# A two-layer graph network on one core: the last chunk of per-step decays is stored by the first edge pass, and that pass's head issues its loads in another order

## Chip, core and metric

The kernel runs on one core of a Trainium2 chip. The metric is device time in microseconds (us). The core has five instruction streams that the profile names PE (TensorE), DVE (VectorE), ACT (ScalarE), POOL (GpSimd) and SP (SyncE, which here only issues DMAs); SPq, ACTq and POOLq are their DMA issues.

## What is computed

Layer 0 is edge attention with hyperbolic distances, layer 1 a second edge attention; each ends in a node stage. The change touches the decays of layer 0, which scale every logit (106250 edges, 8 heads):

```python
dec_in = jnp.concatenate([edge_time[:, None], et], axis=-1)
decay_raw = jnp.tanh(jax.nn.relu(dec_in @ Wd1 + bd1) @ Wd2 + bd2)
decay = jnp.exp(decay_scale[None, :] * decay_raw)
euclid = euclid * decay
...
hyp = -hyp_beta[None, :] * man_dist * decay
logits = alpha * euclid + (1.0 - alpha) * hyp
seg_max = jax.ops.segment_max(logits, dst, num_segments=n)
ex = jnp.exp(logits - seg_max[dst])
agg = jax.ops.segment_sum(v_src * attn[..., None], dst, num_segments=n)
```

## The kernel before, in words

Edges are sorted by destination and cut into 831 tiles of 128; nodes into 53 blocks of 120 (padded to 54). A *step* is one (tile, block) pair: 896 steps in all, of which 883 are real. Four steps make a *quad* (221 quads), sixteen steps a *group* (56 groups).

The program is a sequence of blocks, each with one instruction list per engine, written out by hand; between two blocks all five engines meet at a barrier. No engine begins the next block before the last one is through.

**The front** (`front`, with `prepare`, `edge_rows` and `tables0`) projects all nodes into the table `d_table0`, builds the schedule, and computes the decays by tile (`d_tile_decay`). The passes want them by step, so they are reordered in C = 7 chunks of 128 steps: POOL gathers a chunk by an indirect DMA into one of two SBUF buffers `by_step` (L732; the semaphore is `decays_in`), and SP stores it to `d_decay` (`store_steps`, L697). Chunks 0 to 5 are stored between the table stores (L703); chunk 6 after the last of these. Then SP waits for everything it has stored (L714 to L717), and the block ends.

**The first pass** (`edges0`) runs over the quads. POOL gathers the source rows of a quad from `d_table0` by four indirect DMAs (L1132, 128 rows of 384 values each) into a ring of 12 quads (`rows`, which lies in the same SBUF tensor `pair` as the `by_step` buffers); from quad 12 on it waits for `sums`, which PE raises when a quad is used up. SP loads node numbers for two quads at a time (`load_node`, L1085, two DMAs: 240 KB and 16 KB), gates and decays for a group (`load_group`, L1073 and L1075), and half of the edge features of a quad (`load_feat`, L1094, two DMAs of 16 KB, each with a register read ahead of it); ACT loads the other half.

The pass's *head* is what comes before the loop over quads. On SP, in this order: wait for a zeroed weight tile (`ready`, from DVE), four weight loads (L1108), group 0, the four *link rows* (`link_loads`, L2189 to L2192: small tables that say which groups share a destination), four stores of zeros (L1113), node numbers of quads 0 to 3 (two `load_node`), features of quads 0 to 4 (five `load_feat`). On DVE, in this order: five small instructions (L1144 to L1148), `link_gates`, which waits for all four link rows (L2201 to L2206), the one-hots of quads 0 and 1, which wait for the node numbers (L1159), 66 small instructions for the later join (L1279), then the loop, whose first instruction is L1185. PE needs features, one-hots and rows for a quad; within the loop its time product for quad c+1 (L1353) waits until DVE has used that of quad c (L1185).

Of the kernel before, what the change touches and what calls it, by code (L numbers as in the profile page):

```python
# [26 lines left out]
P = 128  # L27
D = 128
# [3 lines left out]
QS = 4  # L32
GROUPS = 4
BIG = 1e30
H0, H1 = 8, 4
# [13 lines left out]
R0 = 3 * D + H0  # L49
LQ0, RQ0, LAG0, NQN = 4, 12, 7, 2  # L50
# [41 lines left out]
def bc(ap, axis, n):  # L92

    a = ap.unsqueeze(axis)
    shape = list(a.shape)
    shape[axis] = n
    return a.broadcast_to(shape)
# [125 lines left out]
def stage(nc, ctx, prefix, retired=None):  # L223
    def sb(name, shape, dt=F32):
        return ctx.enter_context(nc.sbuf_tensor(f"{prefix}_{name}", shape, dt))

    def pb(name, shape, dt=F32):
        return ctx.enter_context(nc.psum_tensor(f"{prefix}_{name}", shape, dt))

    def sem(name):  # L230
        s = ctx.enter_context(nc.semaphore(f"{prefix}_{name}"))
        if retired is not None:
            retired.append(s.num)
        return s

    return sb, pb, sem
# [373 lines left out]
def tables0(nc, k, ctx):  # L610

    io, sz = k.io, k.sz
    NBP, T = sz.nbp, sz.tiles
    NGR = sz.tile_groups
    C = sz.steps // P
# [3 lines left out]
    sb, pb, sem = stage(nc, ctx, "tab", k.retired)  # L619
# [2 lines left out]
    xall = cut([BN, NBP, D])  # L622
    NX = NBP // 3
    by_step = [part_cut([P, H0 * P]) for part_cut in (Carve(k.pair, NBP * D), Carve(k.pair, NBP * D + H0 * P))]
    xsq = cut([BN, NX, D])
    w2 = cut([P, 2, 32])
    xt = [cut([P, BN]) for u in range(XT)]
# [23 lines left out]
    step_out = [sem(f"step_out{u}") for u in range(2)]  # L651
# [40 lines left out]
    def on_sync(sp, join_tables):  # L692
        sp.dma_start(qm[BN:P, :, :], bc(k.d_typerows, 1, NBP)).then_inc(type_rows_in, 16)

        def store_steps(c):
            sp.wait_ge(k.decays_in[c % 2], 16 * (c // 2 + 1))
            sp.dma_start(k.d_decay[c * P:(c + 1) * P, :], by_step[c % 2]).then_inc(step_out[c % 2], 16)  # L697

        join_tables(sp)
        stored = 0  # L700
        for b in range(NBP):
            sp.wait_ge(row_made, b + 1)
            sp.dma_start(k.d_table0.rearrange("(n y) c -> n (y c)", y=2)[b * BN:(b + 1) * BN, :],  # L703
                         kmv[b % KT][:, :, :, :].rearrange("p y a d -> p (y a d)")).then_inc(row_out[b % KT], 16)
            if b + XT < NBP:
                load_x(sp, b + XT)
            while stored < C - 1 and stored * (P // TG) + 12 <= group_of(b):
                store_steps(stored)
                stored += 1
        while stored < C:  # L710
            store_steps(stored)
            stored += 1
        for u in range(KT):
            sp.wait_ge(row_out[u], 16 * ((NBP + KT - 1 - u) // KT))  # L714
        for u in range(2):
            sp.wait_ge(step_out[u], 16 * ((C + 1 - u) // 2))
        sp.wait_ge(type_rows_in, 16)  # L717

    def first_gpsimd(pl):
# [279 lines left out]
def edges0(nc, k):  # L999

    io, sz = k.io, k.sz
    NBP, S, T = sz.nbp, sz.steps, sz.tiles
    W = W0
    NQUAD = S // QS
    GS = LQ0 * QS
    BQ = 1
    with ExitStack() as ctx:
        sb, pb, sem = stage(nc, ctx, "e0", k.retired)
# [35 lines left out]
        back, spread, scaled, sums, evicted, added = (sem(m) for m in (  # L1044
            "back", "spread", "scaled", "sums", "evicted", "added"))
        vec, signs, distanced = sem("vec"), sem("signs"), sem("distanced")

        def live(i, c):
            return i is not None or 0 <= c < sz.quads

        def group(i, c, per=1, plus=0):
            v = c // LQ0 * per + plus
            return v if i is None else i * (RQ0 // LQ0 * per) + v
# [9 lines left out]
        with nc.Block() as block:  # L1063
            @block.sync
            def _(sp):
                tiles = {}

                def load_group(i, c):
                    u = c // LQ0 % 3
                    g = group(i, c)  # L1070
                    if i is not None or c >= 3 * LQ0:
                        sp.wait_ge(maxed, group(i, c, 1, -2))
                    sp.dma_start(gate[u][:, :], k.d_gate[bass.ds(g * GS, GS), :].unsqueeze(0).broadcast_to([H0, GS, P + 1]))\  # L1073
                        .then_inc(group_in[u], 16)
                    sp.dma_start(decay[u][:, :], k.d_decay[bass.ds(g * GS, GS), :].rearrange("t (h e) -> h t e", h=H0))\  # L1075
                        .then_inc(group_in[u], 16)

                def load_node(i, c):
                    u = c // NQN % 3
                    if i is not None or c >= 3 * NQN:  # L1080
                        sp.wait_ge(oht_built, nth0(i, c - 2 * NQN))
                    g = c // NQN if i is None else i * (RQ0 // NQN) + c // NQN
                    for d, a, b in ((k.d_node, 0, BN), (k.d_type2, BN, P)):
                        rows_of = d.rearrange("(g s) e -> g (s e)", s=NQN * QS)[bass.ds(g, 1), :]
                        sp.dma_start(node[u][a:b, :], rows_of.broadcast_to([b - a, NQN * QS * P])).then_inc(node_in[u], 16)  # L1085

                def load_feat(i, c):
                    if c % 4 == 1 or c == 0:
                        tiles["of"] = load_steps(nc, k, ET.SP, 0, nth0(i, c, QS), 4 if c else 1)
                    if i is not None or c >= 6:  # L1090
                        sp.wait_ge(times, nth0(i, c - 5))
                    for t in range(2):
                        j = (c - 1) % 4 * QS + t if c else t
                        sp.dma_start(feat[c % 6][t * TE_ROWS:(t + 1) * TE_ROWS, :],  # L1094
                                     io["edge_attr"][bass.ds(tiles["of"][j], 1), :, :].rearrange("a r e -> (a r) e"))\
                            .then_inc(feat_in[c % 6], 16)

                def emit(i, c):
                    if c % NQN == 0 and live(i, c + 4):
                        load_node(i, c + 4)  # L1100
                    if c % LQ0 == 0 and live(i, c + LQ0):
                        load_group(i, c + LQ0)
                    if live(i, c + 5):
                        load_feat(i, c + 5)

                sp.wait_ge(ready, 1)
                for t in range(QS):
                    sp.dma_start(wbd[t * TE_ROWS:(t + 1) * TE_ROWS, t, :], io["L0_gnn_Wt"]).then_inc(weights_in, 16)  # L1108
                load_group(None, 0)
                link_loads(nc, k, sp, LQ0 * QS)  # L1110
                for d, w in ((k.d_bound0, W0), (k.d_bound1, W1)):
                    for c0, c1 in ((0, P - 24), (P - 24, w)):
                        sp.dma_start(d[sz.quads * QS:S, :, c0:c1].rearrange("s k w -> (s k) w"),  # L1113
                                     k.iden[0:2 * (S - sz.quads * QS), 24:24 + c1 - c0]).then_inc(zeroed, 16)
                for c in range(0, 4, NQN):
                    load_node(None, c)
                for c in range(5):
                    load_feat(None, c)
                whole(emit)
                sp.wait_ge(zeroed, 64)  # L1120
                chunks = sz.quads // BQ
                for u in range(3):
                    sp.wait_ge(bound_out[u], 16 * ((chunks - u + 2) // 3))

            @block.gpsimd
            def _(pl):
                def gather(i, c):
                    if i is not None or c >= RQ0:
                        pl.wait_ge(sums, nth0(i, c - RQ0 + 1, 2))
                    apart(pl, k.passed)  # L1130
                    for t in range(QS):
                        nc.gpsimd.indirect_dma_start(  # L1132
                            rows[:, c % RQ0 * QS + t, 0:3 * D], None, k.d_table0,
                            bass.IndirectOffsetOnAxis(ap=k.index0[:, c * QS + t:c * QS + t + 1], axis=0))\
                            .then_inc(rows_in[c % RQ0], 16)

                for c in range(sz.quads):
                    gather(None, c)

            @block.vector  # L1140
# [1044 lines left out]
def link_loads(nc, k, sp, LS):  # L2185

    NG, E = k.sz.steps // LS, 2 * LS
    ids = k.d_ent[0].rearrange("(g t) k -> g (t k)", t=LS)
    sp.dma_start(k.link_id[0:NG, 0:E], ids).then_inc(k.links_in, 16)  # L2189
    sp.dma_start(k.link_id[0:NG - 1, E:E + 1], ids[1:NG, 0:1], allow_slow_non_contiguous=True).then_inc(k.links_in, 16)  # L2190
    sp.dma_start(k.link_id[NG - 1:NG, E:E + 1], ids[0:1, 0:1]).then_inc(k.links_in, 16)
    sp.dma_start(k.link_pen[0:NG, 0:E], k.d_ent[1].rearrange("(g t) k -> g (t k)", t=LS)).then_inc(k.links_in, 16)  # L2192
# [552 lines left out]
```

## Time and profile before

| what | us |
|---|---|
| median of 3 runs | 2901.94 |
| the three runs | 2895.34, 2901.94, 2903.29 |
| the profiled execution, its own time | 2894.41 |
| span of the profiled execution, first to last instruction | 2892.6 |
| front | 0 to 260 |
| first pass (`edges0`) | 260 to 1413 |
| first join and node stage | 1413 to 1688 |
| second pass (`edges1`) | 1688 to 2773 |
| second join and node stage | 2773 to 2892.6 |

Since blocks meet at barriers, the stages add up, and a change in one is read from that stage: what ends last there. The chain of waits that the page follows back from the last instruction covers only the last node stage (2% of the span) and says nothing on the stages here. The rows of the timeline are "start, duration, engine, line, operation, output <- inputs, count"; a bracket at the end says how long the engine had been idle and what released it. A DMA's row shows its issue; when its data has landed is a row of its own.

### The profile page before, as it was taken

How to read it: one execution, taken by the hardware profiler on the slowest of the kernel's cores; microseconds unless marked ns; L12 is line 12 of the kernel's file. 1: busy time of each engine (PE TensorE's matmuls, PEld its weight loads, DVE VectorE, ACT ScalarE, POOL GpSimd, SP SyncE). 2: the span in 40 equal slices, each digit the busy share in tenths (PEclk: the TensorE clock that was granted, in tenths of full speed). 3: DMA queues.
4: the chain of work that ended last, by engine and by line, in shares of the span. 5: the costliest groups of instructions: out<-in, count | busy, mean ns of one | idle time of the engine just before them, and what ended most of it. 6: DMA issues, size and time to landing. Idle time of an engine off the chain costs nothing. (4 is left out here: it accounts for less than half of the span.)

```text
span 2892.6 us, 51954 instructions
## 1 busy us (share of the span) xinstructions
PE 2340.6 (81%) x12186; PEld 1777.8 (61%) x12186; DVE 2359.7 (82%) x5937; ACT 1601.5 (55%) x5264; POOL 1773.9 (61%) x1861
## 2 busy tenths in 40 slices
PE   4885999999999999999779947777777777777756
PEld 1342777777777777777535536666666666666655
DVE  7654899999999999999778847777777788777868
ACT  2552555555555555555547665555656566655547
POOL 2003777777777777777320047777777777777645
PEclk9876999999999999999689979888989999888869
DMA  6677777767777777776201143444343433343241
GB/s 120 135 235 215 209 204 202 205 202 207 205 203 205 204 207 205 203 205 195 75 10 35 35 90 86 86 87 87 86 87 86 87 86 83 76 87 86 63 68 45
DMA packets 252890, 383.11 MB, mean 132 GB/s; under 512 B 70470, under 2 KB 169328, under 8 KB 248882
## 3 DMA queue, kind: packets, MB, share of 16 engines
q0 software_dynamic: 84736, 236.04, 31.3%
q1 hardware_dynamic: 124994, 99.12, 12.9%
q10 hardware_dynamic: 42864, 44.64, 6.7%
q8 instruction: 108, 1.77, 0.3%
q14 instruction: 188, 1.54, 0.2%
HBM read 339.13 MB, written 40.46 MB: 131 GB/s over the span
## 5 line engine op out<-in xcount | busy, mean ns | idle before, releaser
L1937 POOL DMA_INDIRECT pair<-d_table,pair x831 | 791.6, 953 | 461.2 <-issue 248.7
L1132 POOL DMA_INDIRECT pair<-d_table,index x884 | 841.6, 952 | 276.4 <-issue 257.4
L1363 PE MATMUL e_p_x<-big,e_oht 128*128 x1768 | 454.7, 380 | 0.0
L2167 PE MATMUL e_p_r<-pair,e_oh 128*122 128x132 f32 x1768 | 295.9, 315 | 118.1 <-ACT pair L2092 84.6
L1363 PEld LDWEIGHTS e_p_x<-big,e_oht 128*128 128x128 f32 x1768 | 336.8, 190 | 46.1
L2072 ACT COPY pair<-pair 128x132 f32 x884 | 199.8, 297 | 295.8 <-SPq L1924 176.2
L2141 PE MATMUL e_p_x<-pair,iden 128*128 128x264 f32 x884 | 313.9, 441 | 46.0 <-ACT pair L2072 31.0
L1309 ACT COPY e_bound<-e_p_r 122x272 f32<-122x272 f32 x442 | 164.4, 384 | 325.5 <-PE e_p_r L1387 297.0
L1996 DVE TENSOR_TENSOR big<-big,pair 120x132 f32 x884 | 210.0, 291 | 162.8 <-ACT pair L2092 141.0
L2167 PEld LDWEIGHTS e_p_r<-pair,e_oh 128*122 128x122 f32 x1768 | 248.2, 209 | 151.0 <-issue 71.5
L2143 PEld LDWEIGHTS e_p_x<-big,e_oht 128*128 128x128 f32 x1768 | 305.7, 215 | 40.8
L1353 PE MATMUL e_p_t<-e_wbd,e_feat 128*128 128x512 f32 x442 | 241.1, 627 | 91.2 <-DVE pair L1185 59.0
L1317 ACT ACTIVATE e_p_x<-e_p_x 128x128 f32<-128x128 f32 x884 | 234.2, 265 | 143.2 <-DVE pair L1190 141.0
L2143 PE MATMUL e_p_x<-big,e_oht 128*128 x1768 | 303.3, 299 | 0.0
L1173 DVE TENSOR_TENSOR big<-big,e_bound 120x136 f32 x884 | 256.9, 291 | 16.6 <-DVE e_lg L1238 13.5
L1361 PE MATMUL e_p_x<-pair,iden 128*128 128x256 f32 x884 | 264.0, 380 | 0.0
L1387 PE MATMUL e_p_r<-pair,e_oh 128*122 128x136 f32 x1768 | 257.2, 290 | 4.9 <-DVE pair L1214 4.9
L1387 PEld LDWEIGHTS e_p_r<-pair,e_oh 128*122 128x122 f32 x1768 | 226.8, 191 | 34.8 <-DVE pair L1214 30.8
L1361 PEld LDWEIGHTS e_p_x<-pair,iden 128*128 128x128 f32 x884 | 168.8, 191 | 118.4 <-issue 106.8
L2053 ACT ACTIVATE e_oht<-e_node,e_unpart 128x512 f32<-128x512 bf16 x221 | 159.6, 722 | 87.6 <-ACT pair L2092 41.7
L2141 PEld LDWEIGHTS e_p_x<-pair,iden 128*128 128x128 f32 x884 | 155.3, 218 | 58.3 <-issue 50.7
L1963 DVE SCALAR_TENSOR_TENSOR e_prod<-e_p_x,e_att 128x512 f32<-128x512 f32 x221 | 152.8, 691 | 45.6 <-PE e_p_x L2143 22.3
(401 smaller groups left out, 4323.4 us busy)
## 6 DMA issues: line engine op xcount, KB each, us to landing
e_node<-d_node ACTq DMA_DIRECT2D x28, 960.0 KB
e_node<-d_node SPq DMA_DIRECT2D x111, 240.0 KB
d_table<-pair SPq DMA_DIRECT2D x54, 360.0 KB, 4.1
pair<-d_table,index POOLq DMA_INDIRECT x884
pair<-d_table,pair POOLq DMA_INDIRECT x831
e_feat<-in_edge_attr ACTq DMA_DIRECT2D x442, 16.0 KB
e_feat<-in_edge_attr SPq DMA_DIRECT2D x442, 16.0 KB
e_gate<-d_gate SPq DMA_DIRECT2D x56, 64.5 KB
```

Source lines behind the costliest of these rows:

```text
L1132: nc.gpsimd.indirect_dma_start(rows[:, c % RQ0 * QS + t, 0:3 * D], None, k.d_table0, bass.IndirectOffsetOnAxis(ap=k.index0[:, c * QS + t:c ...
L1173: v.did(V.tensor_tensor(to, to, bound[a // BQ % 3][0:BN, a % BQ * QS + t, :].unsqueeze(1), ALU.add) ._wait_ge(vec, count["added"]))
L1317: last = A.activation(p_x[c % 2][:, t, D:2 * D], p_x[c % 2][:, t, D:2 * D], ACT.Square, accum_out=d2[c // LQ0 % 3][:, c % LQ0 * QS + t:c % ...
L1353: M(p_t[:, :, :].rearrange("p t d -> p (t d)"), feat[c % 6][:, :], wbd[:, :, :].rearrange("p t d -> p (t d)"), start=True, stop=True).then ...
L1361: M(x[:, 2 * h:2 * h + 2, D:2 * D], k.iden[:, :], rows[:, r + 2 * h:r + 2 * h + 2, D:2 * D], start=True, stop=True)
L1363: last = M(x[:, t, :], oht[c % 3][:, t * P:(t + 1) * P], qm[:, bass.ds(of[t], 1), :], start=False, stop=True, skip_group_check=True)
L1387: last = M(p_r[h][0:R_LAST + 1, t - 2 * h, 0:W], oh[w % 2][:, t, :], rows[:, w % RQ0 * QS + t, 2 * D:R0], start=True, stop=True)
L1937: nc.gpsimd.indirect_dma_start(tiles[:, q % RT * QS + t, :], None, k.d_table1, bass.IndirectOffsetOnAxis(ap=index1[:, q * QS + t:q * QS + ...
L1996: v.did(V.tensor_tensor(to, to, bound[a // BQ1 % 2][0:BN, a % BQ1 * QS + t, :].unsqueeze(1), ALU.add) ._wait_ge(vec, v.base + (v.n - 1)))
L2141: M(x[:, 2 * h:2 * h + 2, 0:W], k.iden[:, :], rows[:, r + 2 * h:r + 2 * h + 2, :], start=True, stop=False)
L2143: last = M(x[:, t, 0:W], oht[c % 4][:, t * P:(t + 1) * P], xd[:, bass.ds(held["blocks"][(c - 1) % 4 * QS + t if c else t], 1), :], start=F ...
L2167: last = M(p_r[h][0:R_LAST + 1, t - 2 * h, 0:W], oh[w % 2][:, t, :], rows[:, w % RQ * QS + t, :], start=True, stop=True)
```

## The change

Three edits.

- The front no longer stores chunk 6, and waits for one store less. POOL's gather of that chunk into `by_step[0]` stays where it was; nothing in the front waits for it to land.
- SP stores the chunk in the pass's head, after group 0: it waits for the gather (`decays_in`) and raises `last_stored`. Two later steps wait for `last_stored`: POOL ahead of the gathers of quad 4, the first ring slot that overlaps the buffer (`held_slot` is 6912 // 1568 = 4), and SP ahead of the load of group 48, the first that reads the chunk.
- The order of SP's head: node numbers of quads 0 and 1 and features of quads 0 to 2 come ahead of group 0; then the store; then node numbers of quads 2 and 3 and features of quads 3 and 4; link rows and zeros come last.

```diff
+    k.last_decays = by_step[(C - 1) % 2]
+    k.held_slot = (NBP * D + (C - 1) % 2 * H0 * P) // (QS * R0)
...
-        while stored < C:
+        while stored < C - 1:
             store_steps(stored)
             stored += 1
...
-            sp.wait_ge(step_out[u], 16 * ((C + 1 - u) // 2))
+            sp.wait_ge(step_out[u], 16 * ((C - u) // 2))
...
                 def load_group(i, c):
                     u = c // LQ0 % 3
                     g = group(i, c)
+                    if g == chunk * P // GS:
+                        sp.wait_ge(last_stored, 16)
...
+                load_node(None, 0)
+                for c in range(3):
+                    load_feat(None, c)
                 load_group(None, 0)
+                sp.wait_ge(k.decays_in[chunk % 2], 16 * (chunk // 2 + 1))
+                sp.dma_start(k.d_decay[chunk * P:(chunk + 1) * P, :], k.last_decays).then_inc(last_stored, 16)
+                load_node(None, NQN)
+                for c in range(3, 5):
+                    load_feat(None, c)
                 link_loads(nc, k, sp, LQ0 * QS)
...
-                for c in range(0, 4, NQN):
-                    load_node(None, c)
-                for c in range(5):
-                    load_feat(None, c)
                 whole(emit)
...
                 for c in range(sz.quads):
+                    if c == k.held_slot:
+                        pl.wait_ge(last_stored, 16)
                     gather(None, c)
```

The order of instructions shows where SP's work stands. On SP, from the last table stores of the front to the link rows of the head, before (the two branches are the barrier between the blocks):

```order
L703 DMA d_table<-pair 120x768 [waits tab_row_made] x3
L697 DMA d_decay<-pair 128x1024 [waits decays_in0]
L943 UNCONDITIONAL_BRANCH [waits tab_step_out0,tab_step_out1,tab_row_out3,tab_type_rows_in,tab_row_out2,er_out,tab_row_out1,tab_row_out0]
L1064 UNCONDITIONAL_BRANCH [waits barrier_Pool_Activation_PE_DVE_SP_release]
L1108 DMA e_wbd<-in_L_gnn_Wt 32x128 [waits e0_ready]
L1108 DMA e_wbd<-in_L_gnn_Wt 32x128 x3
L1073 DMA e_gate<-d_gate 128x1x129
L1075 DMA e_decay<-d_decay 128x1x128
L2189 DMA link_id<-d_ent 56x32
L2190 DMA link_id<-d_ent 55x1
L2191 DMA link_id<-d_ent 1x1
L2192 DMA link_pen<-d_ent 56x32
```

The same engine and place now, in two pieces (the second begins after the features of quads 0 to 2; lines 1079 and 1081 are group 0, 1091 and 1100 node numbers and features, 2201 to 2204 the link rows):

```order
L705 DMA d_table<-pair 120x768 [waits tab_row_made] x3
L945 UNCONDITIONAL_BRANCH [waits tab_step_out0,tab_step_out1,tab_row_out3,tab_type_rows_in,tab_row_out2,er_out,tab_row_out1,tab_row_out0]
L1068 UNCONDITIONAL_BRANCH [waits barrier_Pool_Activation_PE_DVE_SP_release]
L1114 DMA e_wbd<-in_L_gnn_Wt 32x128 [waits e0_ready]
L1114 DMA e_wbd<-in_L_gnn_Wt 32x128 x3
L1091 DMA e_node<-d_node 120x1024
L1091 DMA e_node<-d_type 8x1024
```

```order
L1079 DMA e_gate<-d_gate 128x1x129
L1081 DMA e_decay<-d_decay 128x1x128
L1120 DMA d_decay<-pair 128x1024 [waits decays_in0]
L1091 DMA e_node<-d_node 120x1024
L1091 DMA e_node<-d_type 8x1024
L1100 ISA
L1100 DMA e_feat<-in_edge_attr 32x128
```

The store left the front, stands after the barrier, and all ten feature loads and four node loads moved ahead of the link rows. On POOL, from the barrier on, before:

```order
L943 UNCONDITIONAL_BRANCH
L1125 UNCONDITIONAL_BRANCH [waits barrier_Pool_Activation_PE_DVE_SP_gather]
L1132 DMA pair<-d_table,index 128x384 x48
L1132 DMA pair<-d_table,index 128x384 [waits e0_sums]
L1132 DMA pair<-d_table,index 128x384 x3
```

And now:

```order
L945 UNCONDITIONAL_BRANCH
L1135 UNCONDITIONAL_BRANCH [waits barrier_Pool_Activation_PE_DVE_SP_gather]
L1142 DMA pair<-d_table,index 128x384 x16
L1142 DMA pair<-d_table,index 128x384 [waits e0_last_stored]
L1142 DMA pair<-d_table,index 128x384 x31
L1142 DMA pair<-d_table,index 128x384 [waits e0_sums]
```

The seventeenth gather got a wait; the order of the gathers is the same. The instructions of DVE, PE and ACT stand in the same order as before.

## Rows read from the trace of the kernel before

**Rows 1.** Windows view: PE, PEld, DVE, ACT, POOL busy (count), clock, DMA share, GB/s

```profile
260.00:1413.00 1153.00, 1052.54 (x4974) 806.43 (x4974) 1071.89 (x2678) 604.54 (x2490) 841.60 (x884) 0.98 0.69 197
300.00:1340.00 1040.00, 975.54 (x4654) 746.88 (x4653) 987.18 (x2417) 564.49 (x2340) 787.76 (x828) 1.00 0.72 205
```

**Rows 2.** Views of lines L1132 and L1185: duration ns min/median/max, first and last start

```profile
L1132 POOL DMA_INDIRECT pair<-d_table,index x884: 942/946/1197, 261.4 to 1371.1; - x177
L1185 DVE TENSOR_TENSOR pair<-pair,e_p_t x221: 667/687/690, 286.0 to 1381.5; 128x512 f32<-128x512 f32 x111
```

**Rows 3.** Waits, 300 to 1340 us: who <- whom: us, times, longest

```profile
POOL pair L1132 <- PE e_p_r L1387: 11.3, 37, 0.3
```

**Rows 4.** Timeline of DVE: head of the first pass

```profile
260.92 0.48 DVE L1146 MEMSET e_wbd<- 128x512 f32 x1
...
269.30 0.18 DVE L2201 TENSOR_TENSOR link_cut<-link_id 56x32 f32<-56x32 f32 x1 [7.59 <-DMA link_pen<-d_ent]
...
272.21 0.88 DVE L1159 TENSOR_SCALAR e_oht<-e_node,part 128x512 f32<-128x512 bf16 x2 [1.88 <-DMA e_node<-d_type]
...
286.03 0.68 DVE L1185 TENSOR_TENSOR pair<-pair,e_p_t 128x512 f32<-128x512 f32 x1
```

**Rows 5.** Timeline of SP: the front's end and the pass's head

```profile
250.34 1.27 SPq L703 DMA_DIRECT2D d_table<-pair  x1
257.35 0.34 SPq L697 DMA_DIRECT2D d_decay<-pair  x1
261.43 1.72 SPq L1108 DMA_DIRECT2D e_wbd<-in_L_gnn_Wt  x4
...
265.82 0.31 SPq L2192 DMA_DIRECT2D link_pen<-d_ent  x1
...
267.83 0.36 SPq L1085 DMA_DIRECT2D e_node<-d_node  x1
...
268.94 0.30 SPq L1085 DMA_DIRECT2D e_node<-d_type  x1
```

**Rows 6.** Timeline of POOL around the barrier

```profile
253.12 0.94 POOL L732 DMA_INDIRECT pair<-d_tile_decay,pre_both_i  x1 [15.44 <-DMA d_tile_decay<-pair]
261.38 0.95 POOL L1132 DMA_INDIRECT pair<-d_table,index  x1 [7.33 <-POOLq L943]
```

**Rows 7.** Waits of SP's queue, 249 to 262 us

```profile
SPq L716 <- DMA d_decay<-pair: 2.3, 1, 2.3
```

**Rows 8.** Issues and us to landing: last table store; chunk 6's gather

```profile
d_table<-pair SPq DMA_DIRECT2D x1, 360.0 KB, 4.7
...
pair<-d_tile_decay,pre_both_i POOLq DMA_INDIRECT x1, 4.2
```

**Rows 9.** Narrow timeline of SP: first and last of ten feature loads

```profile
270.08 0.35 SPq L1094 DMA_DIRECT2D e_feat<-in_edge_attr  x1
...
276.09 0.32 SPq L1094 DMA_DIRECT2D e_feat<-in_edge_attr  x1
```

**Rows 10.** View of line L697 (seven chunk stores): issue ns, landing us

```profile
L697 SPq DMA_DIRECT2D d_decay<-pair x7: 342/765/965, 128.2 to 257.4; - x7
...
DMA to landing us min/median/max: 2.6/4.6/5.3
```

**Rows 11.** View of line L1085 (node numbers): issue ns min/median/max

```profile
L1085 SPq DMA_DIRECT2D e_node<-d_node x111: 316/456/1362, 267.8 to 1349.9; - x111
```

**Rows 12.** DMA queues, 270 to 272 us: packets, MB, share of 16 engines

```profile
q1 hardware_dynamic: 157, 0.27, 57.2%
q0 software_dynamic: 62, 0.20, 36.7%
```

**Rows 13.** Timeline of the second pass's head, SP, ACT and DVE

```profile
1689.17 0.37 ACTq L2037 DMA_DIRECT2D e_node<-d_node  x1
...
1690.96 0.31 SPq L2192 DMA_DIRECT2D link_pen<-d_ent  x1
...
1699.51 0.18 DVE L2201 TENSOR_TENSOR link_cut<-link_id 56x32 f32<-56x32 f32 x1 [1.82 <-DMA link_pen<-d_ent]
```

More of the change, by code:

```diff
@@ L1046, in edges0 @@
         vec, signs, distanced = sem("vec"), sem("signs"), sem("distanced")
+        last_stored = sem("last_stored")
+        chunk = math.ceil(S / P) - 1
         def live(i, c):
```

## The prediction, made before the changed kernel ran

> **What bounds the kernel now.** The stages lie end to end, so I read first the windows by stage, then inside the first pass. Its steady part has POOL's issues at 76% of the time, PE at 94% and DVE at 95% with the clock at 1.00, and the DMA engines at 72% [rows 1]. Three candidates, then: DVE and PE, which hand each quad to and fro, or POOL's gathers. The views of the two lines decide. POOL issues 884 gathers from 261.4 to 1371.1, 1.257 us each, so 5.03 us a quad; DVE begins its 221 quads from 286.0 to 1381.5, 4.98 us a quad [rows 2]. DVE is the faster of the two by a hair, yet it starts 24.6 us behind POOL's first gather, and at the end it still begins the last quad 9.5 us after the last gather was issued (1381.5 less 1371.1 + 0.95). In the waits of the steady part DVE and PE never wait for gathered rows, and POOL's wait for the ring is never longer than its usual 0.3 us [rows 3]. So the pass runs at DVE's pace from the moment DVE enters the loop, and POOL's start is not what counts.
>
> What lets DVE enter the loop is in its own timeline. It zeroes the weight tile at 260.92, then waits 7.59 us for the link rows, works 1.03 us on them, waits 1.88 us for the node numbers, starts the one-hots at 272.21, and comes to the loop at 286.03, after 13.82 us without another long wait [rows 4]. So the head is: barrier, link rows, node numbers, fixed DVE work.
>
> **The change, part by part.**
>
> *The front ends earlier.* SP issues chunk 6's store at 257.35 [rows 5]; POOL's last act of the front is that chunk's gather, issued from 253.12 to 254.06 [rows 6]. SP's wait for the store takes 2.3 us more [rows 7], so the front ends at 257.35 + 0.34 + 2.3 = 259.99. Without the store, the last thing that SP waits for is the last table store: issued at 250.34 [rows 5], landed 4.7 us later [rows 8], at 255.04, behind POOL's 254.06. Every engine enters the pass 259.99 - 255.04 = **4.95 us earlier**; SP's head begins at 256.48 instead of 261.43.
>
> *The link rows are issued later.* Before, the last of them goes out 4.39 us into SP's head (261.43 to 265.82) [rows 5]. Now these stand ahead of them as well: four node loads, 267.83 to 269.24 or 1.41 us [rows 5]; ten feature loads with their register reads, from 269.24 to 276.41 or 7.17 us [rows 5, 9]; and the store's issue, 0.34 to 0.97 us with a median of 0.77 [rows 10]. That is **9.35 us more**, so the last link row is issued at 256.48 + 4.39 + 9.35 = 270.2 instead of 265.82. A node load can also take 1.36 us to issue instead of 0.36 [rows 11]; two such would add 2.0. SP's own wait for `decays_in` costs nothing: the gather lands at 253.12 + 4.2 = 257.3 [rows 6, 8], and SP comes to it at about 265. Were that cover gone, the rest of the head behind it (two quads' node numbers and features, and the link rows) would be late by the same time.
>
> *The link rows land later after their issue.* Before, 3.48 us pass from the last issue to DVE's start on them (265.82 to 269.30) [rows 4, 5]. The new head has 512 KB of store and 256 KB of node numbers ahead of them in SP's queue. The store landed 2.6 to 5.3 us after its issue, 4.6 in the median [rows 10], so at about 269.6; the node numbers behind it move at the 0.27 MB in 2 us that SP's queue (q1) got beside the gathers [rows 12], 1.9 us, so to 271.5. A row issued at 270.2 finds some 1.3 us of bytes ahead. I take **1.0 us more**, 4.5 in all. The bounds: 2.6, the store that landed alone (0.9 less than now), and 8.55, the same link row in the second pass's head, where ACT had 960 KB of node numbers on the way (1690.96 to 1699.51) [rows 13], 5.1 more.
>
> In rows 12 SP's queue has 57% of the engines' time and POOL's 37%, both at work at once. The Trainium skill (DMA: Bandwidth & Descriptors, "Queues, rings and completion order") says that each DMA engine takes turns between the queues that have work, a packet at a time, and ("Issuing engines are not separate DMA queues") that transfers of all issuers run on the same 16 engines; this speaks against the move, as a store beside the gathers is not hidden but shares with them. By that rule SP's queue keeps about half here, against a third beside ACT's large load, and the sum stays near the one below; by the second pass's row taken alone it would be 4.1 us higher.
>
> *The wait for node numbers goes.* They are issued some 11 us ahead of the link rows now, so DVE's 1.88 us are saved [rows 4]. The DVE wait that is late next is the one for link rows itself.
>
> *What costs nothing.* POOL's wait ahead of quad 4: its seventeenth gather would come at 261.38 - 4.95 + 16 x 1.257 = 276.5 [rows 2, 6], while the store lands by 265 + 5.3 = 270.3, a margin of 6 us. Were it gone, POOL would stand still with the gathers of quad 4 onward queued behind, and PE would miss rows only when the lead over DVE was used up. SP's wait ahead of group 48 comes hundreds of us later. PE's earlier features buy nothing, since its one-hots come from DVE after the link rows.
>
> The sum for DVE's entry into the loop: -4.95 + 9.35 + 1.0 - 1.88 = **+3.5 us**. It goes through to the end: DVE is the pace of the pass, PE's second quad begins when DVE has used the first, and all later stages begin at barriers. POOL, 4.95 earlier against a loop 3.5 later, would run into its ring at quad 12 and wait there, harmlessly. The profiled execution of 2894.41 us would become 2897.9. It lies at the low end of the three runs (2895.34 to 2903.29), so I add the same 3.5 us to their median: 2905.4.
>
> **The rivals.**
>
> *The link rows fare as in the second pass.* They share with gathers, a store and two kinds of loads. For it: rows 13, the same four transfers, 8.55 us. Against: no 960 KB load is on the way here. From +3.5 this adds 4.1, and a slow store and slow node issues another 0.2 to 2.2, so +7.8 to +9.8: about 2910.7 us. What decides is the landing time; from about 9.7 us, or 8.55 with 1.2 us of slow issues, the change is slower by over 0.3% (8.7 us, about what a measurement of this kernel can tell from no change).
>
> *POOL sets the pace.* Then everything moves with the first gather, by -4.95: 2897.0. For it: POOL's period is the longer one [rows 2] and it never rests. Against: no wait of DVE or PE for rows [rows 3]. It would hold if a gather needed over 9.5 us to be used; chunk 6's, at 2.7 times the bytes, landed in 4.2 [rows 8].
>
> *The front is not shortened by all of that.* If the block's end on POOL waits until its own gather has landed, the front ends at 257.3, not 255.04, and 2.3 us of the gain are missing: +5.8, 2907.7. The trace can't exclude it, since POOL sat at the barrier for 7.33 us anyway [rows 6]; nothing in it speaks for it.
>
> **How the numbers follow.** The forecast (DVE enters the loop 1 to 7 us later) gets 0.70, slow link rows 0.10, POOL's pace 0.06, the longer front 0.08, anything else 0.06. The likeliest case gives **2905.4**. The range takes the fastest run with the lower bounds (store issue 0.34, landing 2.6: +1.2), 2896.5, and reaches up to the slow link rows, 2912: 2896 to 2912. No case is faster by 8.7 us: 0.02 for what I don't see. Slower by that: the slow link rows, 0.10. Within: 0.88.
>
> **What would show it.** The barrier: DVE's wbd memset at about 256.0 (4.95 earlier); at 258.3, the longer front. The link rows: the last issue at 270.2, `link_cut` at 274.7 with a wait of about 18 us ahead of it, and no wait ahead of the one-hots. The loop's first L1185 at 289.5, the last at 1385. POOL: no gap at the seventeenth gather, some us of waiting for the ring from quad 12 on. I am wrong if `link_cut` comes before 269, or if DVE's last quad begins earlier than 1381.5 although its first began later.

## The result, and the profile after

The changed kernel takes **2906.63 us** (median of 20 runs, 2896.42 to 2915.68) beside 2899.49 us for the kernel before in the same comparison (20 runs). The ratio is **1.0036, 95% interval 1.0025 to 1.0048**: some 10 us slower (7 to 14; the two medians are 7.1 us apart). That is about the 0.3% which the prediction set as its bound, and the interval reaches to both sides of it. The profiled execution took 2911.39 us with a span of 2909.6. Its front took 10.5 us longer than that of before, with a lower granted clock of TensorE (0.50 against 0.71 from 220 to 240 us); between profiles with the same code in the front it differed by up to 12 us here. So everything below is measured from an event in the same execution, above all from DVE's memset of the weight tile (L1158, 271.46 us; before 260.92).

The head of the pass on DVE, as in [rows 4]. Columns: start, duration, engine, line, operation, and in brackets the idle time ahead of it.

```profile
271.24 0.15 DVE L1156 TENSOR_SCALAR e_unpart<-part 128x1 f32<-128x1 f32 x1 [8.15 <-PEq L945]
271.46 0.48 DVE L1158 MEMSET e_wbd<- 128x512 f32 x1
...
290.21 0.18 DVE L2213 TENSOR_TENSOR link_cut<-link_id 56x32 f32<-56x32 f32 x1 [17.95 <-DMA link_pen<-d_ent]
...
291.13 0.88 DVE L1171 TENSOR_SCALAR e_oht<-e_node,part 128x512 f32<-128x512 bf16 x2
...
304.93 0.68 DVE L1197 TENSOR_TENSOR pair<-pair,e_p_t 128x512 f32<-128x512 f32 x1
```

DVE waits 17.95 us for the link rows (7.59 before) and no longer for node numbers; the loop begins 33.47 us after the memset instead of 25.11, **8.36 us later**. On SP, as in [rows 5]:

```profile
271.98 1.72 SPq L1114 DMA_DIRECT2D e_wbd<-in_L_gnn_Wt  x4
...
280.74 0.45 SPq L1120 DMA_DIRECT2D d_decay<-pair  x1
...
286.20 0.31 SPq L2204 DMA_DIRECT2D link_pen<-d_ent  x1
```

The last link row goes out 14.22 us into SP's head (4.39 before) and DVE starts on it 4.01 us later (3.48). The barrier ahead of the pass, by the view of the `with nc.Block()` line of the front (engine queue, operation, duration in ns min/median/max, start; first before, then after):

```profile
L943 POOLq DRAIN  x1: 5055/5055/5055, 252.9 to 252.9; - x1
...
L943 SPq DRAIN  x1: 7/7/7, 260.4 to 260.4; - x1
```

```profile
L945 POOLq DRAIN  x1: 7524/7524/7524, 263.4 to 263.4; - x1
...
L945 SPq DRAIN  x1: 7/7/7, 269.5 to 269.5; - x1
L945 SPq EVENT_SEMAPHORE  x1: 17/17/17, 271.1 to 271.1; - x1
```

POOL's block ends in a drain, the instruction that closes an engine's part of a block. It lasted until 257.95 before and until **270.96** after, and there it is what the others wait for: SP is done at 269.5 and goes on at 271.1. What the drain and SP wait for is in the issues (KB, us to landing), as in [rows 8], chunk 6's gather and the last table store:

```profile
pair<-d_tile_decay,pre_both_i POOLq DMA_INDIRECT x1, 6.7
```

```profile
d_table<-pair SPq DMA_DIRECT2D x1, 360.0 KB, 5.9
```

Chunk 6's gather, issued at 263.65, landed 6.7 us later, at 270.34, and the drain ended 0.6 us behind it. Before it was 253.12 + 4.2 = 257.3, and the drain ended 0.6 us behind that. So something in the front does wait for this gather to land, though no wait in the front of the changed kernel names it. The Trainium skill (Perfetto Trace Analysis, "DMA Instruction — SWDGE (GPSIMD)") says that the end shown for such an instruction is when its descriptors are written, not when the data has moved. The trace agrees: the gather's row is 0.94 us long and its data came 6.7 us after its start. The front's gain, read as DVE's idle time at the barrier, is 10.41 - 8.15 = **2.3 us**. The drain is only part of what is missing: SP itself is through no more than 1.5 us ahead of POOL, as the last table store took 5.9 us to land, and not the 4.7 of [rows 8].

The two lines of [rows 2], and POOL's wait of [rows 3]:

```profile
L1142 POOL DMA_INDIRECT pair<-d_table,index x884: 942/946/1199, 271.9 to 1388.2; - x177
```

```profile
L1197 DVE TENSOR_TENSOR pair<-pair,e_p_t x221: 669/687/690, 304.9 to 1401.5; 128x512 f32<-128x512 f32 x111
```

```profile
POOL pair L1142 <- PE e_p_r L1399: 17.8, 37, 6.8
```

POOL now waits for its ring once for 6.8 us (the other 36 waits are its usual 0.3). The last quad begins 1130.0 us after the memset (1401.5 - 271.5), against 1120.6 before: 9.4 later. With 2.3 from the front that is **+7.1 us**, just under the interval's lower end of 7.2; in a second profile of the changed kernel the same reading gives +10.1 (below).

### The profile page after: what moved, and what is told of

Read it like the earlier page. It is cut to its first block and busy times, and to the rows that moved or that the text cites. A ratio compares the mean times of both kernels' runs of the same rounds, so it can differ in the third digit from the quotient of the medians.

```text
span 2909.6 us, 51955 instructions
## 1 busy us (share of the span) xinstructions
PE 2358.8 (81%) x12186; PEld 1786.2 (61%) x12186; DVE 2361.2 (81%) x5937; ACT 1602.7 (55%) x5264; POOL 1774.3 (61%) x1861
## 5 line engine op out<-in xcount | busy, mean ns | idle before, releaser
L1373 PE MATMUL e_p_x<-pair,iden 128*128 128x256 f32 x884 | 264.9, 381 | 10.1 <-DVE e_oht L1171 10.1
L1185 DVE TENSOR_TENSOR big<-big,e_bound 120x136 f32 x884 | 257.4, 291 | 16.4 <-DVE e_lg L1250 13.5
```

Of the source, the lines that this page charges most:

```text
L1185: v.did(V.tensor_tensor(to, to, bound[a // BQ % 3][0:BN, a % BQ * QS + t, :].unsqueeze(1), ALU.add) ._wait_ge(vec, count["added"]))
L1373: M(x[:, 2 * h:2 * h + 2, D:2 * D], k.iden[:, :], rows[:, r + 2 * h:r + 2 * h + 2, D:2 * D], start=True, stop=True)
```

## Experiments

Each profile is read in the same way: DVE's idle time at the barrier, memset to first quad, memset to last quad. "Sum" is the change of the first and the last of these against before. The last column is the measured ratio less 1, in us, with its interval.

| kernel | barrier | first quad | last quad | sum | measured |
|---|---|---|---|---|---|
| before | 10.41 | 25.1 | 1120.6 | | |
| changed | 8.15 | 33.5 | 1130.0 | +7.1 | +10 (7 to 14) |
| changed, again | 9.1 | 35.4 | 1132.0 | +10.1 | +11 (7 to 15) |
| e1 order only | 11.2 | 32.0 | 1129.3 | +9.5 | +5 (1 to 9) |
| e2 store only | 8.0 | 25.7 | 1122.0 | -1.0 | -1 (-6 to 4) |
| e3 gather in the pass | 4.7 | 34.0 | 1130.9 | +4.6 | +6 (1 to 10) |
| e4 links first | 8.6 | 23.4 | 1118.0 | -4.4 | -4 (-9 to 0) |
| e5 links first, gather in pass | 5.0 | 23.2 | 1118.2 | -7.8 | -7 (-12 to -3) |
| e6 links read late | 8.5 | 23.1 | 1120.7 | -1.8 | -6 (-9 to -2) |
| e7 entries first | 5.3 | 17.1 | 1120.5 | -5.2 | -5 (-10 to 0) |
| e8 before, POOL late | 10.6 | 24.8 | 1125.3 | +4.8 | +5 (0 to 10) |
| e9 changed, POOL late | 8.5 | 33.0 | 1129.9 | +7.4 | +8 (3 to 14) |
| e10 before, DVE lighter | 11.0 | 25.5 | 1120.0 | -0.1 | +6 (-1 to 12) |

A sum is read from one execution. In e1 and e6 it lies just outside the measured interval, in the changed kernel at its edge, so differences of a few us between rows are not to be built on by themselves.

**The change taken apart.** e1 makes the new order alone, e2 the moved store alone.

```diff
 e1:             load_node(None, 0)
+                for c in range(3): load_feat(None, c)
                 load_group(None, 0)
+                load_node(None, NQN)
+                for c in range(3, 5): load_feat(None, c)
                 link_loads(nc, k, sp, LQ0 * QS)
 e2:             (old order: group 0, link rows, zeros, nodes, features)
+                sp.wait_ge(k.decays_in[chunk % 2], 16 * (chunk // 2 + 1))
+                sp.dma_start(k.d_decay[chunk * P:...], k.last_decays).then_inc(last_stored, 16)
```

> The kernel before with only the new order of SP's head (nodes 0 and features 0 to 2 ahead of group 0, nodes 2 and features 3 and 4 ahead of the link rows); the store stays in the front. Theory 'link rows late': the last link row is issued 8.8 us later than before (the 9.8 us of the changed kernel less the store's own place in the queue), lands 3.5 to 4.0 us after that, so from DVE's wbd memset to link_cut 17.2 to 17.7 us instead of 8.38, no wait for node numbers, loop entry 7 us later, ratio to before 1.0025. Rival 'POOL sets the pace': the entry is as late but the last quad is not, ratio 1.000. Rival 'the store beside the gathers is what costs': without it the link rows come in under 15 us and the ratio is 1.000.

> The store is moved into the pass, but SP's head keeps its old order and the store comes last in it. Theory 'POOL's block end waits for its own gather': the front ends when the gather of chunk 6 has landed, 2.0 us earlier than before as measured from the same gather (POOL's first gather of the pass still some 7.3 us after the end of that issue), memset to loop entry 25.1 us as before, ratio 0.9993. Rival 'the front ends with the last table store' (as predicted): 4.95 us earlier, ratio 0.9983, and POOL's drain is not the last to end. Rival 'the store in the pass costs': ratio 1.001 or more with the loop entered no later than before less the front's gain.

e1: 17.3 us from memset to `link_cut`, no wait for node numbers, first quad 7 us later, ratio 1.0016 (1.0002 to 1.0031). The loss is in the order. e2: POOL's drain (8.4 us, to 274.3) ends just behind SP's (274.1), DVE's idle time is 2.4 us shorter, ratio 0.9995 (0.9978 to 1.0013), too near to 1 to be told from it. Of the 4.95 us that the prediction gave to the front, 2.4 are there. They are partly lost again: in e2 the store is the head's last issue, POOL waits for it ahead of quad 4, and its last gather and DVE's last quad both come 1.4 us later after the memset than before.

```profile
POOL pair L1140 <- DMA d_decay<-pair: 1.1, 1, 1.1
```

**What the front waits for.** e3 takes the gather out of the block's end (its index tile is kept for the pass; POOL's table gathers start 1.2 us later for it):

```diff
 front, POOL, after the waits of chunk 6:
+            if c == C - 1: break
 first pass, POOL, ahead of the first quad:
+                nc.gpsimd.indirect_dma_start(k.last_decays, ..., k.step_tile[:, chunk:chunk + 1] ...)
```

> The changed kernel, with chunk 6's gather issued as POOL's first act in the first pass instead of its last in the front; POOL still waits in the front for the decays that it reads. Theory 'POOL's block end waits for its own gather': POOL's drain falls from 5.1 and 7.5 us to under 2 us, SP's drain behind the last table store becomes the last to end, and the front is 1.5 to 2.7 us shorter than the changed kernel's, as read from DVE's last operation of the front to its first in the pass (8.15 us there). Memset to loop entry stays 33.5 us. Ratio to before about 1.0015 where the changed kernel had 1.0025 by its terms. Rival 'the drain has a length of its own': it lasts 5 us or more without a gather in flight, and the front is no shorter.

```profile
L948 POOLq DRAIN  x1: 1132/1132/1132, 254.2 to 254.2; - x1
...
L948 SPq DRAIN  x1: 7/7/7, 259.8 to 259.8; - x1
```

With no gather on the way POOL's drain lasts 1.13 us, as in e5 and e7, and SP's last table store ends the front. DVE idles 4.73 us, 3.4 us less than in the changed kernel and 5.7 less than before. In each of the ten profiles with the gather in the front the drain ended 0.6 us after the gather had landed (4.2 to 7.8 us after its issue). So the drain does wait for it: shown.

The 3.4 us are not this wait alone. The last table store also lands sooner:

```profile
d_table<-pair SPq DMA_DIRECT2D x1, 360.0 KB, 4.2
```

That is 1.7 us less than in the changed kernel, beside the 1.5 by which POOL's drain outlasted SP there. Over all profiles this store took 4.2 to 4.8 us to land without the gather in the front (e3, e5, e7) and 4.7 to 8.2 with it. In the second profile of the changed kernel, e2, e4, e6 and e9, where it took 7.3 to 8.2, SP was through only 0.05 to 0.2 us ahead of POOL: there, by these rows, a drain that doesn't wait would have gained no more than that.

**Whether the link rows are the whole loss.**

```diff
 e4, SP's head:
+                link_loads(nc, k, sp, LQ0 * QS)
                 sp.wait_ge(ready, 1)
                 (weight tile, then as the changed kernel without the link rows)
 e6, DVE's head (SP's as in the changed kernel):
                 (first one-hots, 66 entry operations)
+                link_gates(nc, k, dve, v, LQ0 * QS, H0, 64)
                 whole(emit)
```

> The changed kernel, with the four link rows as SP's first issues in the pass, ahead of the weight tile's four. Theory 'link rows late is the whole loss': the link rows are there 5 us into the pass, DVE then waits for node numbers instead, which are issued some 4 us into SP's head and land 2.5 to 4.3 us later; memset to one-hots 6.5 to 8.5 us (11.29 before, 19.67 in the changed kernel), memset to loop entry 20.3 to 22.3 us (25.1 and 33.5); with 2 us from the front 5 to 7 us faster than before, ratio 0.998. Rival 'POOL then sets the pace': DVE's last quad would come 1116 to 1118 us after the memset by its own pace, while POOL's last gather is issued by 1110.4 and its rows must land; if that takes over 6 us the gain stops there, and waits for gathered rows show in the pass: ratio 0.9985 to 0.9995.

> The changed kernel with SP's order kept and DVE's five operations on the link rows moved behind its first one-hots and its 66 entry operations, just ahead of the loop. Theory 'the wait for link rows is the whole loss': DVE comes to the link rows some 20 us after the memset, when they have landed (18.75 us in the changed kernel), and does not wait; memset to loop entry 21.5 to 24 us instead of 33.5 and 25.1; with 2 us from the front 3 to 6 us faster than before, ratio 0.998 to 0.999. Rival 'the new head's traffic slows everything': the one-hots or the entry operations get a long wait, entry over 30 us, ratio 1.001 or more.

> The changed kernel itself, timed beside the experiments of the same set. By the terms read so far (DVE's last operation of the front to its first quad 35.7 us before, 41.8 us in the changed kernel) 6 us slower than before, ratio 1.0021; in its first comparison 1.0036. The gather of chunk 6 takes 6.5 to 8 us to land and POOL's drain ends 0.6 to 0.7 us behind it, within 2 us of SP's.

e4: `link_cut` 2.4 us after the memset, a wait of 4.7 us for node numbers in its place, first quad at 23.4; 0.9985 (0.997 to 1.0). e6 keeps SP's order and only lets DVE read the link rows later: first quad at 23.1 instead of 33.5, 0.9981 (0.9969 to 0.9993), against 1.0038 (1.0023 to 1.0053) for the changed kernel timed in the same set. That settles it: the loss is DVE's wait for link rows.

```profile
L1196 DVE TENSOR_TENSOR pair<-pair,e_p_t x221: 667/686/690, 298.4 to 1396.0; 128x512 f32<-128x512 f32 x111
```

In the second profile of the changed kernel the rows landed 5.7 us after their issue instead of 4.0, which is why its first quad comes 2 us later still. But look at e6's last quad (line above; the memset is at 275.3): with DVE 10 us earlier in the loop than in the changed kernel it stands at 1120.7, where before stood with its first quad 2 us later.

**What sets the pace of the pass.** e5 joins e3 and e4. e7 also puts the first node numbers ahead of the weight tile and 32 of the 66 entry operations ahead of the link rows, so that DVE waits for no load.

> Both single steps that shortened something, together: link rows as SP's first issues, and chunk 6's gather as POOL's first act of the pass. Theory 'the two add up': barrier idle of DVE 4.7 to 5.5 us (8.6 with links first alone), memset to loop entry 23.4 us, 6 to 7 us faster than before, ratio 0.9978. Rival 'POOL sets the pace once DVE enters early': POOL's first table gather is 1.25 us later and its last with it, waits for gathered rows show, ratio 0.9985 to 0.999.

> Links and the first node numbers ahead of the weight tile on SP, chunk 6's gather in the pass, and 32 of DVE's 66 entry operations ahead of the link rows, so that no load is waited for. If DVE's entry into the loop is all that counts: memset to loop entry 16 to 17.5 us, 13 to 15 us faster than before, ratio 0.995. If POOL sets the pace from then on: its first table gather comes some 1.7 us after the memset, its last is issued 1111.6 us after that at 5.03 us a quad, and the last quad comes no earlier than 1116 us after the memset (1120.6 before); with 5.7 us from the front 9 to 10 us faster, ratio 0.9968, with waits for gathered rows or a ring wait of POOL no longer than its usual 0.3 us.

e5 is the fastest, 0.9976 (0.996 to 0.9991): faster than both kernels. e7 enters the loop 6 us earlier than e5 and gets nothing for it: its last quad is 2 us later, 0.9984 (0.9966 to 1.0001). POOL is held up in neither: no wait of it in the pass is over 0.3 us. So tests of the pace itself: e8 delays POOL's first gather in the kernel before, e9 in the changed one, and e10 takes work from DVE (it leaves out three quarters of the products of queries and gathered keys).

```diff
 e8 (before), POOL, ahead of its loop:
+                pl.wait_ge(k.links_in, 64)
 e9 (changed), the same place:
+                pl.wait_ge(node_in[0], 32)
 e10 (before), DVE:
-   V.tensor_tensor(key, key, p_x[c % 2][:, :, 0:D], ALU.mult)
+   V.tensor_tensor(key[:, 0:1, :], key[:, 0:1, :], p_x[c % 2][:, 0:1, 0:D], ALU.mult)
```

> The kernel before, where POOL waits for the link rows ahead of its first gather of the pass, so that it starts some 7.5 us later (0.5 us after the memset before, about 8 here); nothing else moves. As the prediction argued ('DVE sets the pace; POOL is 24.6 us ahead at the start and still 10 us ahead at the end') the last quad comes only late by what that lead can't take up: if a gather needs 4 us to be used, 1.5 us; memset to last quad 1122, ratio 1.0005. Theory 'the two were level': the kernels with an early DVE stopped 8.0 to 9.3 us after the last gather's issue, before stood at 10.4, so 1 to 2.4 us of the 7.5 are taken up and the last quad is 5 to 6.5 us later: memset to last quad 1126 to 1127, ratio 1.002.

> The changed kernel, where POOL waits for the first node numbers ahead of its first gather, some 6 to 7 us later than now. In the changed kernel POOL waits 6.7 us for its ring in the pass, as DVE is late: both theories say that this takes the delay up, memset to last quad 1130 to 1132 as without it (0 to 2 us more), POOL's wait for the ring falls to its 0.3 us each, ratio to before 1.0037 as the changed kernel's. Rival: a later start of the gathers also frees SP's queue, the link rows land earlier and the entry comes before 33 us; or POOL's delay goes through in full, ratio 1.006.

> The kernel before, where DVE's multiplication of each quad's gathered keys with the queries runs over the first of the quad's four tiles alone (this leaves three quarters of those products out); all waits stay. DVE's operation falls from 0.69 us to about 0.2 us, 105 us over 221 quads. Theory 'POOL paces the pass from quad 12 on, DVE follows at a fixed number of gathers': the period stays 5.02 us a quad for both engines, DVE's start of a quad behind its last gather falls from 10.9 us by one or a few steps of 1.25 us (one gather) and stays there, the last quad comes 1 to 6 us earlier, ratio 0.998 to 0.9995. Theory 'DVE sets the pace' (as the prediction has it): POOL was held back by it, so the period falls below 5.0 us a quad and the pass is 20 us shorter or more, ratio under 0.993.

POOL's first gather and DVE's first quad in e8, and below it the lighter operation and the two lines of e10:

```profile
L1132 POOL DMA_INDIRECT pair<-d_table,index x884: 942/946/1202, 275.9 to 1387.1; - x177
```

```profile
L1186 DVE TENSOR_TENSOR pair<-pair,e_p_t x221: 668/686/690, 293.3 to 1393.8; 128x512 f32<-128x512 f32 x111
```

```profile
L1190 DVE TENSOR_TENSOR pair<-pair,e_p_x x221: 272/286/290, 289.2 to 1384.7; 128x128 f32<-128x128 f32 x111
```

```profile
L1185 DVE TENSOR_TENSOR pair<-pair,e_p_t x221: 668/686/690, 288.5 to 1383.0; 128x512 f32<-128x512 f32 x111
```

```profile
L1132 POOL DMA_INDIRECT pair<-d_table,index x884: 942/946/1177, 263.5 to 1377.9; - x177
```

e8: POOL starts 6.9 us later (7.4 after the memset), DVE's first quad is not later (24.8), and the last quad is **4.7 us later** all the same; 1.0018 (1.0 to 1.0035). It is not the plain delay: POOL's gathers also take 1.5 us longer from first to last, and DVE stands 3.8 us closer behind them (below). e9: a delay of 5.8 us costs the changed kernel nothing; POOL's wait of 6.8 us for the ring shrinks to 0.6 in exchange. e10: 0.39 us less for DVE in each of 221 quads, 87 us, and the last quad comes only 0.6 us earlier; 1.002 (0.9998 to 1.0042). So DVE is not the pace. Windows view of e10, as in [rows 1]:

```profile
300.00:1340.00 1040.00, 951.00 (x4657) 743.49 (x4656) 913.65 (x2416) 569.13 (x2334) 788.87 (x825) 1.00 0.72 204
```

DVE is busy for 88% instead of 95%, and PE for 91% instead of 94%, and the pass gains nothing by it. DVE comes to stand some 5 us closer behind the gathers, but POOL needs 4.7 us more for its 884, as 79 of them last over 1.0 us instead of 24; why, no run shows. What speaks for POOL as the pace of the steady part: nothing holds its gathers (no gap between two is over 0.33 us before, or in e8 and e10), and DVE's time a quad, from quad 40 to 200, goes with POOL's from one execution to the next (5.018 us on both in e4, 5.024 and 5.023 before, 5.035 on both in e8). No run takes work from PE alone, so PE is ruled out as the pace by these figures only, not by a test of its own.

How DVE stands behind POOL is read from the timelines of the two: a quad's start on DVE less the start of its fourth gather. Before, it is 10.8 to 10.9 us at quads 40, 120 and 200; in e5 8.4 at all three, with 5.019 us a quad on both engines. At quad 120 it is 13.4 us in the changed kernel, e1, e3 and e9, 10.9 in the kernel before and e2, 9.6 in e4, e6 and e7, 8.4 in e5 and 7.1 in e8: steps of 1.25 us, one gather, apart. It is settled by quad 12 in most; e7 slips from 7.1 to 9.6 by quad 40; only e10, with the lighter DVE, has no fixed distance: from quad 40 on it moves between 5.4 and 8.1 us, where each of the others stays within 1.3 us. What holds DVE at such a step, with no wait for rows among its waits, was not tried and stays open.

## Where the prediction was wrong, and where it was right

The forecast of 2905.4 us lies 1.2 us from the median of 2906.63, inside its range, and that nearness is luck: its sum was +3.5 us, and against the kernel before timed beside it the change costs some 10 (7 to 14). The base of 2901.94 from three runs was 2.5 us above the median of 20, which hid part of the miss. Slower was right. The outcome slower by over 0.3%, given 0.10, is where the ratio of 1.0036 lies, though the interval doesn't exclude less.

- **"Every engine enters the pass [...] 4.95 us earlier": this step failed.** It was 2.3 us (1.3 in the second profile). The prediction took POOL's block as over when its last issue was, at 254.06; its drain waits for the gather. The rival "the front is not shortened by all of that", given 0.08, named the mechanism and expected 2.7 us earlier. That "nothing in it speaks for it" was an oversight: the view of the front's block line had POOL's drain of 5.06 us, which ended 0.6 us behind the landing. A second term was too small as well: the last table store landed 5.9 and 8.2 us after its issue in the two profiles of the changed kernel, not 4.7. Both landings that the prediction read, 4.2 us for the gather and 4.7 for the store, were the shortest of the ten profiles with that gather in the front; the nine others had 6.7 to 7.8 and 5.9 to 8.2.
- **Link rows issued 9.35 us later:** 9.83. **Landing 1.0 later:** 0.5 in the first profile, 2.2 in the second. e1 and e3 give the store's part: 3.7 us from last issue to `link_cut` in e1, which has no store in the pass, and 3.7 in e3, which has it (3.5 in e9). The store alone thus doesn't decide the landing, and the 1.0 is in three of four profiles too much. The gathers beside it count for more: in e8, where POOL waits until the rows are in and SP's order is that of before, it is 1.75 us instead of 3.48. The rival's 8.55 us was never seen where DVE waited for the rows. The Trainium skill (DMA: Bandwidth & Descriptors, "Queues, rings and completion order") says that each DMA engine takes turns between the queues that have work; e8 agrees with that, 1.75 us with POOL's queue empty against 3.48 with both at work.
- **Node wait gone, -1.88:** so it was, and the head by itself came out as its terms say: 9.35 + 1.0 - 1.88 = +8.47 predicted, +8.36 measured from memset to first quad.
- **"So the pass runs at DVE's pace from the moment DVE enters the loop": this step failed too.** With 87 us less work for DVE (e10) the pass was no faster; a later POOL (e8) made it slower, an earlier DVE (e7) did not make it faster. The rival "POOL sets the pace", given 0.06, had the engine but not the time: it moved everything with the first gather and reckoned neither with the ring nor with DVE's distance behind the gathers. "It goes through to the end" came near only because the changed kernel's DVE was late enough for the ring: the 8.36 us became 6.6 us more for POOL from its first to its last gather (1116.3 us, 1109.7 before), with its wait of 6.8 us in them, and 2.75 us more distance at the end (13.23 us from the last gather's start to the last quad, 10.48 before), together the 9.4 measured. An earlier entry, as in e7, would not have gone through. The rows said it could be so: POOL's 5.03 us a quad against DVE's 4.98 [rows 2], where DVE's mean is lower only because its first seven quads, with the pipeline still filling, take 2.4 to 4.8 us.
- **POOL's wait ahead of quad 4 costs nothing:** 0.3 us there, no gap. **Ring wait from quad 12:** 6.8 us, as said, but not harmless: POOL doesn't make it up again, and it is most of the 9.4 us that the pass lost.

## What to carry to other kernels

Before a transfer is moved out of a stage's end, look at every engine's drain at that barrier, not at its last issue: a gather in flight holds POOL's block open until it lands, and the gain ends at the next one to finish. Take a landing time from more than one profile: the shortest of ten is a poor term for a sum. In a queue's order, put first what the engine that starts the loop waits for; four small link rows moved behind 15 more issues cost more than the store had saved. And two engines with the same mean period are no proof which of them is the pace: delay one and lighten the other.

## What the runs showed of the hardware

POOL's end-of-block drain lasted 5.1 to 8.7 us with a gather of 128 rows in flight, ending 0.6 us behind its landing in ten profiles, and 1.13 us without in three. The same gather beside the last three table stores took 4.2 to 7.8 us to land from one execution to the next, and 4.3 to 6.2 as the first act of the next stage (e3, e5, e7). The last table store of 360 KB took 4.7 to 8.2 us with that gather in flight and 4.2 to 4.8 without. Four small link rows landed 1.75 us after the last issue with no gathers beside them and 3.48 with. DVE, with no wait for gathered rows in the kernel before, kept its distance behind the gathers from quad 40 to 200 (10.8 to 10.9 us at quads 40, 120 and 200), and from kernel to kernel this distance differed by whole gathers of 1.25 us.
